# An attention-and-FFN kernel: the last output block takes its residual rows inside its sum and leaves by way of ScalarE

## What was changed

The narrow sum of row tile 1 is opened by a product of the identity with that tile's residual rows, ahead of the wait for the first narrow weight piece. VectorE's addition for that block goes. ScalarE waits for the sum itself, copies it from PSUM to SBUF, waits for the copy, and issues the store. The squares of the last weight piece, which stood before the store in ScalarE's program, now stand behind it.

```diff
+        last_ready = sem("last_ready")
...
             for i, (first, n, c) in enumerate(WL_PARTS):
+                if c == 1 and first == 0:
+                    t, c0, c1 = Y_PARTS[-1]
+                    pe.matmul(y_ps[-1], ident[:, :], x1[:, t, c0:c1], start=True, stop=False)
                 pe.wait_ge(wl_loaded[i], 16)
                 for t in range(OT):
                     for k in range(first, first + n):
...
+                        opened = c * OT + t == len(Y_PARTS) - 1
                         mm = pe.matmul(y_ps[c * OT + t], acts8[:, k, t * P:(t + 1) * P], w8_linear[c][:, k, :],
-                                       start=(k == 0), stop=(k == HB - 1))
+                                       start=(k == 0 and not opened), stop=(k == HB - 1))
...
-            for i in range(LATE):
+            def square_late(i):
+
                 values, loaded = weights(f"l{len(WL_PARTS) - LATE + i}")
                 act.wait_ge(loaded, 16)
                 act.wait_ge(squared, PAIRS // 2 + i)
                 A.activation(square[:, 0, 0:values.shape[1]], values, ACT.Square, accum_out=late_sumsq[:, i:i + 1]).then_inc(squared, 1)
+
+            for i in range(LATE - 1):
+                square_late(i)
             t, c0, c1 = Y_PARTS[-1]
-            act.wait_ge(out_ready, len(Y_PARTS))
+            act.wait_ge(y_ready, len(Y_PARTS))
+            A.copy(out_t[:, t, c0:c1], y_ps[-1]).then_inc(last_ready, 1)
+            act.wait_ge(last_ready, 1)
             act.dma_start(T["out"][t * P:(t + 1) * P, c0:c1], out_t[:, t, c0:c1]).then_inc(stored, 16)
+            square_late(LATE - 1)
...
             add_rows(2)
-            add_rows(3)
             dve.wait_ge(bad_summed, 1)
```

## The program it belongs to

```python
x = x + _L0_xattn_ref(ctx_512, _layernorm(x, axis=-1), ...)     # x1 in the kernel
x = x + _L0_ffn_ref(_layernorm(x, axis=-1), L0_ffn_w_gating, L0_ffn_w_linear)

def _L0_ffn_ref(x, w_gating, w_linear):
    ff_gate = _qdot(x, w_gating[0])                # _qdot: both sides cast to fp8 e4m3
    activations = jax.nn.gelu(ff_gate) * _qdot(x, w_gating[1])
    return _qdot(activations, w_linear)            # (2048 -> 512)
```

## The kernel as it stood

| | before |
|---|---|
| time, median of 3 (lowest to highest) | 57.47 us (57.38 to 57.98) |
| the profiled execution's own time | 57.54 us |
| span of its slowest core (all cores) | 56.0 us (55.0 to 56.0) |
| granted TensorE clock | 0.997 to 1.0 of full speed on every core |
| busy: PE, DVE, ACT, POOL | 83%, 68%, 59%, 22% |
| chain that ended last: DMA, DVE, PE | 43%, 23%, 21% |

### One profiled run, no edit

How to read it: one execution, slowest core, us unless ns; L and a number is a source line. 1 busy time by engine, 2 the same in 40 slices (tenths; PEclk the granted TensorE clock), 3 DMA queues, 4 the chain that set the end, 5 groups by cost and what they waited for, 6 DMA issues and landing times.

```text
span 55.9 us, 1106 instructions; the slowest of 8 cores (55.0 to 56.0 us)
## 1 busy us (share of the span) xinstructions
PE 46.7 (83%) x394; PEld 36.8 (66%) x394; DVE 37.8 (67%) x101; ACT 33.1 (59%) x68; POOL 12.3 (22%) x31
## 2 busy tenths in 40 slices
PE   2999996989999969998839999999999384709950
PEld 2999974775856838855639988988885052206930
DVE  0700899594197399289644989999999995109970
ACT  0800835222499666207904999999999999200650
POOL 4300049993000000400249991000000000000000
PEclk9999999999999999999999999999999999999999
DMA  0589899999999999999999999899999999996163
GB/s 0 92 281 205 270 277 266 287 239 88 94 86 86 84 81 78 81 89 81 81 85 82 85 73 88 69 88 74 84 78 93 88 82 86 72 67 56 53 232 94
DMA packets 3463, 6.40 MB, mean 114 GB/s; under 512 B 641, under 2 KB 1921, under 8 KB 3330
## 3 DMA queue, kind: packets, MB, share of 16 engines
q0 software_dynamic: 2304, 3.15, 72.7%
q1 hardware_dynamic: 1008, 3.12, 19.9%
q10 hardware_dynamic: 146, 0.07, 0.4%
HBM read 15.24 MB, written 0.52 MB: 282 GB/s over the span
## 4 chain that ended last, share of the span: by engine, by line
DMA 43%; DVE 23%; PE 21%; POOL 5%; issue 2%; ACT 2%; DVEq 0%
DMA f_w_linear<-wl 34%; DMA s_x_t<-x 9%; PE f_bank L320 7%; PE f_bank L305 4%; DVE f_top L514 3%; PE f_bank L312 3%; PE f_bank L283 3%; DVE f_onehot L519 3%; DVE f_x_less L549 2%; DVE f_x L552 2%; PE f_bank L268 2%; DVE f_bn L557 2%; DVE f_xq L566 2%; POOL f_w_linear L244 2%; DVE f_e L626 2%
## 5 line engine op out<-in xcount | busy, mean ns | idle before, releaser
L348 PE MATMUL f_bank<-f_x_T,f_w_gating 128*128 128x256 fp8e4 (+1 forms) x160 | 14.4, 251 | 0.0
L348 PEld LDWEIGHTS f_bank<-f_x_T,f_w_gating 128*128 128x128 fp8e4 x160 | 13.0, 98 | 1.3
L378 PE MATMUL f_bank<-f_w_linear,f_acts 128*128 128x384 fp8e4 (+1 forms) x64 | 7.7, 273 | 3.5 <-DMA f_w_linear<-wl 3.5
L378 PEld LDWEIGHTS f_bank<-f_w_linear,f_acts 128*128 128x128 fp8e4 x64 | 4.7, 98 | 6.5 <-DMA f_w_linear<-wl 4.8
L320 PE MATMUL f_bank<-s_W,f_h_T 128*128 128x256 f32 x32 | 7.7, 390 | 0.0
L263 PE MATMUL f_bank<-f_idle 128*128 128x128 bf16 x66 | 6.3, 283 | 1.0 <-DVE f_idle L506 1.0
L320 PEld LDWEIGHTS f_bank<-s_W,f_h_T 128*128 128x128 f32 x32 | 5.6, 189 | 1.6 <-DVE f_h_T L542 0.5
L263 PEld LDWEIGHTS f_bank<-f_idle 128*128 128x128 bf16 x66 | 6.0, 134 | 1.0 <-DVE f_idle L506 1.0
L244 POOL DMA_DIRECT2D f_w_gating<-wg x8 | 4.8, 626 | 5.8 <-DMA s_x_t<-x 5.8
L503 DVE SCALAR_TENSOR_TENSOR f_seen<-f_w_gating,f_seen 128x512 uint32<-128x512 uint32 x8 | 5.5, 684 | 0.0
L464 ACT ACTIVATE f_gelu<-f_gate 128x512 bf16<-128x512 bf16 x8 | 5.0, 630 | 0.3
(11 more groups left out here) (94 smaller groups left out, 62.2 us busy)
## 6 DMA issues: line engine op xcount, KB each, us to landing
f_w_gating<-wg POOLq DMA_DIRECT2D x8, 256.0 KB, 18.2
s_x_t<-x SPq DMA_DIRECT2D x2, 512.0 KB, 5.6
s_W<-W SPq DMA_DIRECT2D x1, 1024.0 KB, 12.1
f_w_linear<-wl POOLq DMA_DIRECT2D x4, 192.0 KB, 17.9
s_first<-first SPq DMA_DIRECT2D x1, 546.0 KB, 8.6
out<-f_e SPq DMA_DIRECT2D x2, 192.0 KB, 2.1
f_w_linear<-wl POOLq DMA_DIRECT2D x1, 128.0 KB, 19.9
f_w_linear<-wl POOLq DMA_DIRECT2D x1, 64.0 KB, 20.0
```

The lines of the kernel that those rows point to most:

```text
L348: mm = pe.matmul(dst[j % 2][:, i * OWN + r0:i * OWN + r1], w[:, g, k, i * P:(i + 1) * P], x_T[:, k, r0:r1], start=(k == 0), stop=(k == KD ...
L378: mm = pe.matmul(y_ps[c * OT + t], acts8[:, k, t * P:(t + 1) * P], w8_linear[c][:, k, :], start=(k == 0), stop=(k == HB - 1))
```

## Expected

The prediction took the last store to end the kernel before, with 0.5 us to spare for the flag; a flag 0.85 us later would let about 0.35 to 0.5 us through, giving 57.9 us, range 57.5 to 58.25 us.

## On the chip

The edit cost 2.0% of the run time.

| | before | after |
|---|---|---|
| time, median of 10 runs each | 57.64 us (57.02 to 58.55) | 58.77 us (58.08 to 59.44) |
| profiled execution's own time | 57.54 us | 58.32 us |
| span of its slowest core | 56.0 us | 56.4 us |
| that time less that span | 1.54 us | 1.92 us |

The ratio is 1.0203, with a 95% interval of 1.0148 to 1.0259: slower by 1.17 us. Ratios, and differences in us taken from them, compare only executions in which neither die ran slow, while the medians take all, so the two can differ by some tenths of a us. The two profiled executions differ by 0.78 us only: 0.4 us of it shows in the spans, and 0.38 us lies between the span and the time. That of the changed kernel was one of its faster ones (58.32 us against a median of 58.77 us).

What follows compares the result with a forecast made beforehand.

Steps and rivals of the forecast that it cites:

- ScalarE's copy: ScalarE's copy of the narrow sum: about 0.27 us, estimated from 374 ns for twice the columns.
- What the flag loses: Flag at the kernel's end: near 55.3 us instead of 54.46 us, 0.85 us later.
- three terms: Last squares before the flag: follow sum and copy, then an issue holding ScalarE's queue 0.39 us, and take 0.52 us.
- The step that failed: SyncE's last wait, for a store, leaves the flag 0.5 us to spare; about 0.35 to 0.5 us reaches the end.
- The identity product: On TensorE before the narrow sum: perhaps 0.3 us, mostly hidden by the 0.2 us wait for weights.
- The store: Last store: issued near 53.95 us, 0.25 us earlier, worth nothing once SyncE no longer waits for it.
- The rival: Identity product hides wholly, squares overlap the store's issue, flag stays in slack: end at 57.25 us; no separate chance given.

Runs made afterwards that it cites:

- a very early flag: The kernel before with the flag made early, from the squares of the activations alone: 59.09 us, ratio 1.0537 (1.0405 to 1.067).

## Review

### Why the prediction was wrong: the last wait of SyncE was not slack for the flag

The prediction was 57.9 us, 0.43 us above the 57.47 us of the kernel before; the change cost 1.17 us. (The kernel before itself measured 57.64 us here, 0.17 us more.) The main cause of the 1.17 us is the place of the last weight piece's squares. Behind the store they make the flag 0.80 us later after the last product (1.61 against 0.81 us). All but 0.1 us of that reaches the end. With the squares alone put back in front, and the identity product and ScalarE's copy kept, the changed kernel went from 57.84 to 56.73 us, where the kernel before took 56.63 us on the same chip. In the kernel before, moving those squares alone behind the store cost 0.74 us (0.16 to 2.48%).

- **What the flag loses.** It was forecast to come 0.85 us later: 0.1 us by the identity product, and the rest by three terms, the wait for sum and copy, ScalarE's queue held for 0.39 us by the issue, and 0.52 us of squares. This mechanism was right: the issue took 0.39 us, the squares began 0.11 us behind it and took 0.52 us, and the flag is 0.80 us later after the sum. With the sum 0.22 us later it is 1.02 us in all, so the forecast was 0.17 us short.
- **The step that failed.** "With 0.5 us to spare" the prediction took SyncE's last wait, for a store, off this, and let 0.35 to 0.5 us reach the end. SyncE did give its wait away, and the span from the last product on grew by 0.41 us only (2.42 to 2.83 us). But the other four engines don't wait for the store. Each loads the flag and branches, and TensorE is the last of them: its branch ends 0.70 us later behind the last product (2.83 against 2.12 us). What follows behind the span went with it: the traces record further semaphore updates there, up to the end of what is timed, and the last of them moved by 0.69 us (4.09 to 4.78 us behind the last product). Delaying the flag alone by 0.48 us, with all stores in place, cost 0.5 us (ratio 1.0091, 1.0053 to 1.013), though the prediction would have let it vanish in the 0.5 us.
- **How much slack there was.** The traces of all kernels, 72 cores together, give it. The last semaphore update comes 1.97 us after TensorE's branch ends or 1.50 us after SyncE's last instruction, whichever is later; this meets the record within 0.05 us below and 0.14 us above. So a wait of SyncE for a store costs nothing as long as SyncE ends less than 0.47 us behind TensorE. In the kernel before it ended 0.36 us behind it on the slowest core (55.972 against 55.615 us), and less than 0.47 us behind on six of the eight. There the end was already set by way of the flag, and the flag had no slack. Only 0.1 us of its delay was lost on the way, as the load and branch of TensorE took less time (1.21 against 1.29 us from the start of the flag, medians). The fit was made to these traces, and one experiment, the delayed flag, bears on it alone.
- **The identity product.** It was taken to cost 0.3 us and to hide mostly, with 0.1 us left. On the cores least held up by later weight pieces, the sum is ready 0.22 us later (2.84 against 2.62 us, counted from VectorE's fold behind the last wide piece; 2.84 us too on four cores of the kernel with the identity product alone). Alone, with VectorE copying, it made the kernel 0.74% slower (0.18 to 1.29%). This step was mis-sized by some 0.1 us. ScalarE's copy took 0.27 us, as forecast.
- **The store.** It was to be issued 0.25 us earlier and to be worth nothing. Its issue starts 0.39 us earlier after the sum, 0.17 us in all, and SyncE no longer waits for it.
- **The rival.** The way to end faster was that the squares overlap the issue of the store and the flag stays in its slack. They did not overlap. They began 0.50 us after the issue began (54.42 against 53.92 us).

The sum of these now reads: 0.80 us of flag after the sum, 0.22 us of identity product, less the 0.1 us by which TensorE's load and branch were shorter, 0.9 us. Measured were 1.17 us (0.85 to 1.49 us by the interval of the ratio); what the other 0.25 us are, if they are more than noise, is not shown.

The Trainium skill, Perfetto Trace Analysis, section "Per-instruction lifecycle: what the profiler-reported window actually captures", says of an instruction of the sequencer alone that its wait and the propagation of its semaphore lie outside what the profile records. For the wait the trace of the kernel before agrees: SyncE's last record on core 1 lasts 49 ns, and the 0.5 us that it waited for the store are not in it. What the semaphore updates behind the span are for, no run here shows.

### What to carry to other kernels

A wait of one engine at the very end is slack for that engine's path alone. Ask for every engine what lets it leave the program, and take the distance from that event to the measured time, not to the end of the span. Where the branch of all engines hangs on a check, as here, put the check's work in front of the last store on a shared queue: putting the squares back there took 1.1 us off the changed kernel. Before moving work behind an issue, add the issue's own time (0.39 us here) to what waits for that work.

### What the runs showed of the hardware that was not expected

- The time between the longest span and the measured time is not constant. It was 1.35 us with a very early flag, 1.55 us for the kernel before, and 1.86 to 1.88 us in the four with a late flag (the changed kernel on two chips, the squares behind the store alone, the flag alone delayed; medians). The order follows how long before the span's end the flag came: 4.7, 1.6 and 1.2 us. The semaphore updates behind the span tell which engine counts. With the early flag, where TensorE had left over 3.1 us before SyncE, the last came 1.50 to 1.61 us after SyncE's last instruction. In the four with a late flag, where both left within 0.15 us, it came 1.92 to 2.11 us after TensorE's branch. In the kernel before it came 1.93 to 2.18 us after TensorE's branch.
- TensorE's branch on the flag is far longer than that of any other engine. The lines of the branch, core 1 of the kernel before (duration in ns, then start in us):

```profile
L1001 POOLq COMPARE_BRANCH  x1: 65/65/65, 55.1 to 55.1; - x1
L1001 PEldq COMPARE_BRANCH  x1: 478/478/478, 55.1 to 55.1; - x1
L1001 ACTq COMPARE_BRANCH  x1: 68/68/68, 55.2 to 55.2; - x1
L1001 DVEq COMPARE_BRANCH  x1: 84/84/84, 55.2 to 55.2; - x1
L1001 SPq COMPARE_BRANCH  x1: 64/64/64, 55.3 to 55.3; - x1
```

  So TensorE leaves it at 55.6 us, 0.4 us ahead of the span's end. After the change it does so at 56.3 us, 0.1 us ahead of the span's end at 56.4 us:

```profile
L1012 PEldq COMPARE_BRANCH  x1: 393/393/393, 55.9 to 55.9; - x1
```

  The Trainium skill, Advanced Engine Details and Errata, section "Control Flow Timing", gives about 108 ns for a compare-and-branch. The traces of all kernels here show 64 to 84 ns on four engines and 379 to 482 ns on TensorE; there the measurement decides.
